# A strip of 32 array columns for each head in self-attention's product with the values

## The chip, the cores and the metric

The kernel runs on one core of a Trainium2 chip. Its time is the device time of one execution in microseconds (us), on that core. The core has TensorE (PE in the profile, with its weight loads listed apart as PEld), VectorE (DVE), ScalarE (ACT), GpSimd (POOL) and SyncE (SP), which each run their own list of instructions in order and wait for one another by semaphores. Products are written to eight banks of PSUM, everything else lies in SBUF or in device memory.

## The reference

One decoder layer on 32 sequences of 112 tokens, 256 wide. All inputs are float32.

```
x = x + attn(layernorm(x))                 # 16 heads of 16
x = x + xattn(layernorm(x), ctx, mask)     # 4 query heads of 64, one key/value head, 375 context rows
x = x + ffn(layernorm(x))                  # 8 experts, each token goes to the best of them

def attn(x):
    q, k, v = (x @ Wq.T, x @ Wk.T, x @ Wv.T)          # each split in 16 heads of 16
    energy = einsum('nhqd,nhkd->nhqk', q, k)
    attn = softmax(energy / sqrt(16))
    return einsum('nhql,nhld->nhqd', attn, v)          # the product that is changed
```

## The kernel before

The program has two parts. A loop goes over the 32 sequences (b) and does self-attention, cross-attention and the choice of the expert; the tokens go out to device memory sorted by expert. After it 35 tiles of 128 sorted tokens go through the experts (lines 672 to 696). The change touches the loop alone.

The loop is a pipeline written out by hand. In one turn i of `iteration` TensorE works on five sequences at once, in an order that is fixed in the code: N = i+2 (layernorm turned), S = i+1 (scores of self-attention), C = i (values of self-attention, keys of cross-attention), L = i-1 (cross-attention), R = i-2 and Q = i-3 (choice of the expert). The other engines have their own fixed lists for a turn. An instruction that needs another engine's result waits for that engine's semaphore and everything behind it on its own engine waits too.

The part that is changed, for sequence C. `prob` holds the exponentials of the scores, not yet divided, as [112 keys, 16 heads, 112 queries], from ScalarE (line 793, two halves of 8 heads). `v1` holds the values of each head, 16 columns, and a column of ones, 17 in all. `self_pv` (line 522) multiplies, with `v1` as the weights and `prob` as the moving operand, so a head's result is 17 rows (16 values and the sum of the exponentials) by 112 queries, in float32. Six heads (PH) share one block of 102 rows (PR) and 112 columns in bank 5, and three blocks (PG) hold the 16 heads, the last with four. A head's weights are 102 columns wide: its own 17, at the place that is the head's in its block, and zeros. The products of six heads are added up in the bank, so each head's rows get its own result and zeros from the others. The weights overlap in `v1_flat`, where `v_places` finds a head's columns.

`self_pv` runs in two calls of 8 heads, one for each half of the exponentials. Between them stand the second half of cross-attention's scores for the maximum (`cross_max`, line 492) and two small counts (`router_count`, lines 582 and 583). Behind them come the queries and keys of the next sequence (`qk`, line 447). Then `pv_turn` (line 407, a helper that all transposes share) turns the three blocks, which ScalarE has copied to SBUF in the meantime (`pvT_copy`, line 728), into [112 queries, 16 x 17] in bank 5. VectorE divides the values by the sums and adds them to x (`self_out`, lines 1027 to 1032). Then come cross-attention's scores (`cross_exp`, line 510), which wait for POOL's diagonal of maxima (line 1321), which waits for VectorE's maximum of `cross_max` (line 1021).

ScalarE puts the values into `v1` (`v_copy`, line 760) in three instructions, one for each block. The zeros and ones in `v1` are written once, before the loop (lines 1149 to 1152).

One more place is used below: `router_red` (line 572), which has 16 columns of weights, stands between `out_proj` (line 557) and a product of self-attention's scores (line 501). Each float32 product shows in the trace as two weight loads and two passes, a bfloat16 product as one of each.

Of the kernel before, what the change touches and what calls it, by code (L numbers as in the profile page):

```python
# [25 lines left out]
ACT = mybir.ActivationFunctionType  # L26
AX = mybir.AxisListType

P = 128
B, T, D = 32, 112, 256  # L30
# [3 lines left out]
H, HD = 16, 16  # L34
# [11 lines left out]
WE = 2 * KC * F  # L46
EARLY = 5 * WE
SELF = 6144
PH = 6
PG = -(-H // PH)  # L50
PR = PH * (HD + 1)
R = GD + 1


# [29 lines left out]
def decoder(nc, a, out):  # L84
    with ExitStack() as ctx:
# [74 lines left out]
        xn = carve(T, [D])  # L160
        xnT = carve(P, [KC, T])
        kT = carve(P, [KC, T])
        v1_flat = carve(T, [(H + 1) * PR])
        v1 = v1_flat[:, 0:H * PR].rearrange("p (h r) -> p h r", h=H)
        pvT = carve(PR, [PG, T])
        kxT = carve(R, [S])
        qxT = carve(R, [G * T])
        vx = carve(KP, [KT, R])
# [39 lines left out]
        prob = over(T, H * T).rearrange("p (h t) -> p h t", h=H)  # L208
# [47 lines left out]
        out_ps = b5[0:T, 0:D]  # L256
        qk_ps = b6[:, 0:4 * T].rearrange("p (k t) -> p k t", k=4)
        v_ps = b6[0:T, 0:D]
        pvT_ps = b5[0:PR, 0:PG * T].rearrange("p (g t) -> p g t", g=PG)
        pv_ps = b5[0:T, 0:H * (HD + 1)].rearrange("p (h r) -> p h r", h=H)  # L260
        kv_ps = b7[0:KP, 0:KT * 2 * GD].rearrange("p (k n) -> p k n", k=KT)
        kxT_ps = b7[0:GD, 0:S]
        x3T_ps = b7[:, 0:KC * T].rearrange("p (k t) -> p k t", k=KC)
# [33 lines left out]
            s(n)  # L297
        Z = S_
        block = ctx.enter_context(nc.Block())

        def v_places(g, heads, n):

            step = PR + HD + 1
            first = PH * g * PR
            return v1_flat[:, first:first + heads * step].rearrange("p (h s) -> p h s", s=step)[:, :, 0:n]

        def plain(eng):

# [95 lines left out]
        def _(pe):  # L404
            def turn(dst, src, rows, cols):
                plain(pe)
                return pe.transpose(dst, src, ident[0:rows, 0:rows])  # L407
# [106 lines left out]
            def self_pv(b, c):  # L514


                pe.wait_ge(Z["act_v"], b + 1)
                if not isinstance(b, int) or b > 1:
                    pe.wait_ge(Z["dve_x2"], b - 1)
                pe.wait_ge(Z["act_sexp"], KC * b + c + 1)  # L520
                for h in range(HC * c, HC * c + HC):
                    mm = pe.matmul(pvT_ps[:, h // PH, :], v1[:, h, :], prob[:, h, :],  # L522
                                   start=(h % PH == 0), stop=(h % PH == PH - 1 or h == H - 1))
                if c == KC - 1:
                    mm.then_inc(Z["pe_pv"], 1)

            def pv_turn(b):
                pe.wait_ge(Z["act_pvT"], b + 1)
                for g in range(PG):
                    rows = min(H - PH * g, PH) * (HD + 1)  # L530
                    mm = turn(b5[0:T, PR * g:PR * g + rows], pvT[0:rows, g, :], rows, T)
                mm.then_inc(Z["pe_pvT"], 1)

            def cross_pv(b, C_on):
# [190 lines left out]
        def _(act):  # L725
# [29 lines left out]
            def v_copy(b):  # L755
                act.wait_ge(Z["pe_v"], b + 1)
                act.wait_ge(Z["pe_pv"], b)
                for g in range(PG):
                    heads = min(H - PH * g, PH)
                    v = act.activation(v_places(g, heads, HD), v_ps[:, PH * HD * g:PH * HD * g + HD * heads]  # L760
                                       .rearrange("p (h d) -> p h d", h=heads), ACT.Copy)
                v.then_inc(Z["act_v"], 1)

            def pvT_copy(b):
                act.wait_ge(Z["pe_pv"], b + 1)
# [177 lines left out]
        def _(dve):  # L943
# [198 lines left out]
            def link(ins):  # L1142

                step[0] += 1
                ins.then_inc(Z["c_setup"], 1)
                dve.wait_ge(Z["c_setup"], step[0])

            dve.memset(ones[:], 1.0)
            link(dve.memset(v1_flat, 0.0))
            for g in range(PG):  # L1150
                heads = min(H - PH * g, PH)
                dve.memset(v_places(g, heads, HD + 1)[:, :, HD:HD + 1], 1.0)
            dve.memset(vx[:, :, GD:R], 1.0)
            dve.memset(neghalf[:], -0.5)
            dve.memset(ones_f[:], 1.0)
# [294 lines left out]
```

## Time and profile before

| | |
|---|---|
| median of 3 runs | 1069.91 us (1068.71 to 1071.03) |
| span of the profiled execution | 1070.0 us |
| TensorE busy | 1004.2 us (94%) |
| VectorE busy | 548.0 us (51%) |
| ScalarE busy | 497.5 us (47%) |
| GpSimd busy | 286.4 us (27%) |

The median is over three runs. The profile is of one execution, whose own time is shown as its span, from the first to the last instruction. Busy time of TensorE counts each product from its start until its result is written, and products follow one another before that, so the durations of products overlap; the distance between two starts tells how long TensorE was held. Line numbers are those of the kernel before.

### The profile page before, as it was taken

To read this page: it belongs to the slowest core of one execution; us is meant where nothing else is said; L and a number is where in the kernel's file an instruction comes from. 1 tells how busy PE (TensorE), PEld (TensorE's weight loads), DVE (VectorE), ACT (ScalarE), POOL (GpSimd) and SP (SyncE) were. 2 spreads that over 40 slices of the span, in tenths; PEclk is the share of its full clock that TensorE was granted. 3 is DMA by queue.
4 is the path that set the end of the run, shared out by engine and by line. 5 is a ranking of instruction groups with operands and counts; after the bars stand their busy time and mean duration, and the time that the engine had idled before them with its cause. 6 is when DMAs were issued, how large, how long until landed. Compare 5 with 4: busy or idle time off the path is not lost.

```text
span 1070.0 us, 23425 instructions
## 1 busy us (share of the span) xinstructions
PE 1004.2 (94%) x6554; PEld 779.2 (73%) x6555; DVE 548.0 (51%) x1589; ACT 497.5 (47%) x1476; POOL 286.4 (27%) x466
## 2 busy tenths in 40 slices
PE   4899999999999999999999999998639999999994
PEld 3677677777677777677777777775239999999994
DVE  3567666667666766676766666665311111111110
ACT  1345544545544545544455544454114545554451
POOL 2223323323323323323233323222101122122121
PEclk9999999999999999999999999999559999999998
DMA  4222232222232222221111111143031111111110
GB/s 132 71 67 63 64 91 69 70 76 61 65 94 63 70 76 61 75 86 50 46 52 42 59 43 50 56 156 137 17 108 46 47 56 48 50 55 45 54 51 12
DMA packets 30489, 70.45 MB, mean 66 GB/s; under 512 B 4978, under 2 KB 13697, under 8 KB 30210
## 3 DMA queue, kind: packets, MB, share of 16 engines
q1 hardware_dynamic: 23874, 53.43, 16.5%
q0 software_dynamic: 6016, 15.68, 4.6%
q10 hardware_dynamic: 576, 1.05, 0.3%
q8 instruction: 12, 0.20, 0.1%
q14 instruction: 11, 0.09, 0.0%
HBM read 56.72 MB, written 14.32 MB: 66 GB/s over the span
## 4 chain that ended last, share of the span: by engine, by line
PE 91%; issue 1%; DVE 1%; DMA 1%; ACT 1%; SPq 1%; POOL 0%; POOLq 0%; ACTq 0%; DVEq 0%
PE pair L685 12%; PE bank L696 11%; PE pair L501 9%; PE bank L522 9%; PE pair L510 7%; PE bank L539 7%; PE bank L407 6%; PE bank L447 5%; PE bank L416 4%; PE bank L460 3%; PE bank L557 3%; PE bank L454 2%; PE pair L474 2%; PE pair L492 2%; PE pair L502 2%; PE pair L511 2%
## 5 line engine op out<-in xcount | busy, mean ns | idle before, releaser
L728 ACT ACTIVATE arena<-bank 128x224 f32<-128x224 f32 (+5 forms) x355 | 136.1, 404 | 316.6 <-PE bank L407 94.6
L685 PEld LDWEIGHTS pair<-arena 128*128 128x128 f32 x1120 | 134.7, 197 | 6.2 <-issue 4.5
L685 PE MATMUL pair<-arena 128*128 128x128 f32 x1120 | 135.1, 280 | 3.9 <-ACT arena L728 3.9
L696 PE MATMUL bank<-mem,arena 128*128 x560 | 126.8, 379 | 0.4 <-ACT arena L922 0.4
L1312 POOL TENSOR_SCALAR_AFFINE_SELECT mem<-arena 112x896 bf16<-112x896 f32 x64 | 64.7, 1011 | 221.9 <-DVE arena L1013 194.6
L501 PE MATMUL pair<-mem,arena 128*112 128x448 f32 x256 | 119.9, 549 | 0.0
L696 PEld LDWEIGHTS bank<-mem,arena 128*128 128x128 f32 x560 | 103.7, 190 | 13.6 <-issue 0.6
L522 PE MATMUL bank<-mem,arena 112*102 112x112 f32 x1024 | 110.3, 261 | 0.2 <-DVE arena L1176 0.2
L407 PE MATMUL bank<-ident,arena 112*128 112x112 f32 (+5 forms) x704 | 92.4, 254 | 16.3 <-DVE arena L954 12.0
L922 ACT ACTIVATE arena<-pair,arena 128x128 f32<-128x128 f32 x280 | 76.0, 384 | 60.3 <-PE bank L696 58.5
L522 PEld LDWEIGHTS bank<-mem,arena 112*102 112x102 f32 x1024 | 102.7, 168 | 0.5 <-DVE arena L1176 0.4
L407 PEld LDWEIGHTS bank<-ident,arena 112*128 112x128 f32 (+5 forms) x704 | 71.1, 130 | 42.8 <-issue 33.3
L510 PE MATMUL pair<-arena 65*125 65x448 f32 x192 | 91.9, 560 | 2.7 <-POOL neg_diagx L1321 2.7
L1386 POOL DMA_INDIRECT out_x<-out_row,out_token x35 | 34.7, 992 | 213.2 <-DVE out_token L1258 207.0
L1249 DVE COPY arena<-mem 128x1024 f32 x35 | 24.4, 696 | 120.5 <-PE pair L685 118.9
L1013 DVE TENSOR_REDUCE arena<-pair 112x8 f32<-112x896 f32 x64 | 69.4, 1086 | 28.8 <-PE pair L474 28.7
L793 ACT ACTIVATE mem<-pair 112x896 f32<-112x896 f32 x64 | 58.0, 907 | 56.1 <-PE pair L502 56.1
L539 PE MATMUL bank<-probx,arena 125*65 125x448 f32 x192 | 79.0, 547 | 0.6 <-ACT probx L805 0.6
L805 ACT ACTIVATE probx<-pair 125x448 f32<-125x448 f32 x96 | 52.2, 543 | 58.6 <-PE pair L511 58.6
L1257 DVE SCALAR_TENSOR_TENSOR out_row<-bank,arena 128x256 f32<-128x256 f32 x35 | 16.9, 484 | 115.2 <-PE bank L696 110.6
L987 DVE TENSOR_TENSOR mem<-bank,misc 128x896 f32<-128x896 f32 x64 | 69.5, 1088 | 0.1
L447 PE MATMUL bank<-arena,mem 128*128 128x112 f32 x512 | 64.2, 280 | 1.8 <-ACT arena L728 1.8
(141 smaller groups left out, 1576.6 us busy)
## 6 DMA issues: line engine op xcount, KB each, us to landing
arena<-in_ctx SPq DMA_DIRECT2D x32, 375.0 KB
ctxT<-in_ctxT SPq DMA_DIRECT2D x32, 375.0 KB, 3.0
mem<-in_w SPq DMA_DIRECT2D x20, 512.0 KB, 6.4
mem<-in_w SPq DMA_DIRECT2D x2, 3072.0 KB, 12.3
arena<-sorted_x POOLq DMA_DIRECT2D x35, 129.0 KB, 2.4
arena<-sorted_x SPq DMA_DIRECT2D x35, 128.0 KB, 2.1
mem<-in_x SPq DMA_DIRECT2D x32, 112.0 KB, 5.7
sorted_x<-pad SPq DMA_DIRECT2D x5, 257.0 KB, 3.8
```

Source lines behind the costliest of these rows:

```text
L407: return pe.transpose(dst, src, ident[0:rows, 0:rows])
L447: mm = pe.matmul(qk_ps[:, o, :], wqk[:, c, P * o:P * o + P], xnT[:, c, :], start=(c == 0), stop=(c == KC - 1))
L501: pe.matmul(dst, kT[:, c, :], qexp[c][:, 4 * n:4 * n + 4, :], start=True, stop=False)
L510: pe.matmul(dst, kxT[:, KP * t:KP * t + KP], qxT[:, :], start=True, stop=False)
L522: mm = pe.matmul(pvT_ps[:, h // PH, :], v1[:, h, :], prob[:, h, :], start=(h % PH == 0), stop=(h % PH == PH - 1 or h == H - 1))
L539: mm = pe.matmul(pvxT_ps, vx[:, t, :], probx[:, t, :], start=(t == 0), stop=(t == KT - 1))
L685: mm = pe.matmul(hT_ps[odd][:, k, :], w1_now[:, c, P * k:P * k + P], xsT[:, c, :], start=(c == 0), stop=(c == KC - 1))
L696: mm = pe.matmul(y_ps, hidT[:, k, :], w2[:, e, FC + k, :], start=False, stop=(k == FC - 1))
L728: return act.activation(dst, src, ACT.Copy)
L922: g = act.activation(hidT[:, k, :], hT_ps[odd][:, k, :], ACT.Gelu, bias=b1_now[:, k:k + 1])
L987: dve.tensor_tensor(qexp[c], qk_ps[:, c, :].unsqueeze(1).to_broadcast([P, HC, T]), head_of.unsqueeze(2).to_broadcast([P, HC, T]), ALU.mult)\
L1013: dve.tensor_reduce(nm[:, HC * c:HC * c + HC].rearrange("p (a h) -> p a h", a=2), U[c][0:T, :, 0:4 * T].rearrange("p a (h t) -> p a h t", ...
```

## The change

Each head gets 32 columns of weights of its own: its 16 values, the ones, and 15 zeros. Heads h, h+1, h+2, h+3 write to rows 0 to 31, 32 to 63, 64 to 95 and 96 to 127 of bank 5, so each uses its own strip of 32 of the array's 128 columns. Nothing is added up in the bank any more: each product is on its own. Four heads (PH) share a block, now of 128 rows, and there are four blocks (PG). `pv_turn` turns four blocks of 128 rows; the turned result has 32 columns a head in place of 17. ScalarE puts the values into `v1` in one instruction, and copies a result of 128x448 where it was 102x336. `v_places` is gone.

```diff
-PH = 6
-PG = -(-H // PH)
-PR = PH * (HD + 1)
+PR = 32
+PH = P // PR
+PG = H // PH
...
-        v1_flat = carve(T, [(H + 1) * PR])
-        v1 = v1_flat[:, 0:H * PR].rearrange("p (h r) -> p h r", h=H)
-        pvT = carve(PR, [PG, T])
+        v1 = carve(T, [H, PR])
+        pvT = carve(P, [PG, T])
...
-        pvT_ps = b5[0:PR, 0:PG * T].rearrange("p (g t) -> p g t", g=PG)
-        pv_ps = b5[0:T, 0:H * (HD + 1)].rearrange("p (h r) -> p h r", h=H)
+        pvT_ps = b5[:, 0:PG * T].rearrange("p (g t) -> p g t", g=PG)
+        pv_ps = b5[0:T, 0:H * PR].rearrange("p (h r) -> p h r", h=H)
...
                 for h in range(HC * c, HC * c + HC):
-                    mm = pe.matmul(pvT_ps[:, h // PH, :], v1[:, h, :], prob[:, h, :],
-                                   start=(h % PH == 0), stop=(h % PH == PH - 1 or h == H - 1))
+                    rows = slice(PR * (h % PH), PR * (h % PH) + PR)
+                    mm = pe.matmul(pvT_ps[rows, h // PH, :], v1[:, h, :], prob[:, h, :], start=True, stop=True)
...
                 for g in range(PG):
-                    rows = min(H - PH * g, PH) * (HD + 1)
-                    mm = turn(b5[0:T, PR * g:PR * g + rows], pvT[0:rows, g, :], rows, T)
+                    mm = turn(b5[0:T, P * g:P * g + P], pvT[:, g, :], P, T)
...
-                for g in range(PG):
-                    heads = min(H - PH * g, PH)
-                    v = act.activation(v_places(g, heads, HD), v_ps[:, PH * HD * g:PH * HD * g + HD * heads]
-                                       .rearrange("p (h d) -> p h d", h=heads), ACT.Copy)
-                v.then_inc(Z["act_v"], 1)
+                copy(v1[:, :, 0:HD], v_ps.rearrange("p (h d) -> p h d", h=H)).then_inc(Z["act_v"], 1)
...
-            link(dve.memset(v1_flat, 0.0))
-            for g in range(PG):
-                heads = min(H - PH * g, PH)
-                dve.memset(v_places(g, heads, HD + 1)[:, :, HD:HD + 1], 1.0)
+            link(dve.memset(v1, 0.0))
+            dve.memset(v1[:, :, HD:HD + 1], 1.0)
```

TensorE's order in a turn of the loop, before, around the product (line 522) and the turn back (line 407, 112x102 and 112x68):

```order
L492 MATMUL pair<-arena 112x375 x2
L407 MATMUL bank<-ident,arena 128x112 x2
L522 MATMUL bank<-mem,arena 102x112 x8
L492 MATMUL pair<-arena 112x375 x2
L582 MATMUL bank<-onehot,tri 112x8
L583 MATMUL bank<-onehot,ones 112x8
L522 MATMUL bank<-mem,arena 102x112 x8
L447 MATMUL bank<-arena,mem 128x112 x8
L407 MATMUL bank<-ident,arena 112x102 x2
L407 MATMUL bank<-ident,arena 112x68
L510 MATMUL pair<-arena 125x448
```

The same place in the changed kernel, where the product is line 516, the transposes line 400 and the others have moved by 6 to 8 lines:

```order
L485 MATMUL pair<-arena 112x375 x2
L400 MATMUL bank<-ident,arena 128x112 x2
L516 MATMUL bank<-mem,arena 32x112 x8
L485 MATMUL pair<-arena 112x375 x2
L574 MATMUL bank<-onehot,tri 112x8
L575 MATMUL bank<-onehot,ones 112x8
L516 MATMUL bank<-mem,arena 32x112 x8
L440 MATMUL bank<-arena,mem 128x112 x8
L400 MATMUL bank<-ident,arena 112x128 x4
L503 MATMUL pair<-arena 125x448
```

No group has moved. The product writes 32 rows a head in place of 102, and the turn back is four instructions of 128 columns in place of three.

## Rows read from the trace of the kernel before

**Rows 1.** The page: busy time, granted clock in 40 slices, chain that ended last.

```profile
PE 1004.2 (94%) x6554; PEld 779.2 (73%) x6555; DVE 548.0 (51%) x1589; ACT 497.5 (47%) x1476; POOL 286.4 (27%) x466
...
PEclk9999999999999999999999999999559999999998
...
PE 91%; issue 1%; DVE 1%; DMA 1%; ACT 1%; SPq 1%; POOL 0%; POOLq 0%; ACTq 0%; DVEq 0%
PE pair L685 12%; PE bank L696 11%; PE pair L501 9%; PE bank L522 9%; PE pair L510 7%; PE bank L539 7%; PE bank L407 6%; PE bank L447 5%; PE bank L416 4%; PE bank L460 3%; PE bank L557 3%; PE bank L454 2%; PE pair L474 2%; PE pair L492 2%; PE pair L502 2%; PE pair L511 2%
```

**Rows 2.** Windows: stretch, length, busy us by engine, granted clock, DMA share, GB/s.

```profile
94.30:709.00 614.70, 613.94 (x4025) 444.14 (x4025) 416.49 (x1220) 307.64 (x918) 193.81 (x325) 1.00 0.22 66
```

**Rows 3.** Timeline of TensorE, 480 to 516: start, us, operation, count, idle before.

```profile
481.15 1.95 PE L447 MATMUL bank<-arena,mem 128*128 128x112 f32 x16
...
500.37 1.70 PE L522 MATMUL bank<-mem,arena 112*102 112x112 f32 x16
501.90 0.50 PE L492 MATMUL pair<-arena 65*112 65x375 bf16 x2
502.25 0.17 PE L582 MATMUL bank<-onehot,tri 112*112 112x8 bf16 x1
502.27 0.19 PE L583 MATMUL bank<-onehot,ones 112*112 112x8 bf16 x1
502.33 1.76 PE L522 MATMUL bank<-mem,arena 112*102 112x112 f32 x16
503.92 1.95 PE L447 MATMUL bank<-arena,mem 128*128 128x112 f32 x16
505.71 0.40 PE L407 MATMUL bank<-ident,arena 102*112 102x102 f32 x3
505.95 0.96 PE L510 MATMUL pair<-arena 65*125 65x448 f32 x2
```

**Rows 4.** Groups by form: weights, moving operand, count, busy us, mean ns.

```profile
L522 PE MATMUL bank<-mem,arena 112*102 112x112 f32 x1024 | 110.3, 261 | 0.2 <-DVE arena L1176 0.2
...
L572 PE MATMUL bank<-arena 128*16 128x112 f32 x128 | 18.7, 269 | 0.4 <-ACT arena L728 0.4
...
L572 PEld LDWEIGHTS bank<-arena 128*16 128x16 f32 x128 | 10.0, 98 | 12.0 <-issue 11.0 <-ACT arena L728 0.8
```

**Rows 5.** Timeline of TensorE around the 16-column product, same columns.

```profile
492.37 1.03 PE L454 MATMUL bank<-mem,arena 128*112 128x256 f32 x4
493.23 1.03 PE L407 MATMUL bank<-ident,arena 112*64 112x112 f32 x8
...
495.99 1.03 PE L557 MATMUL bank<-wo,arena 128*112 128x256 f32 x4
496.94 0.56 PE L572 MATMUL bank<-arena 128*16 128x112 f32 x4
497.43 1.00 PE L501 MATMUL pair<-mem,arena 128*112 128x448 f32 x2
...
498.47 0.92 PE L501 MATMUL pair<-mem,arena 128*112 128x448 f32 x2
```

**Rows 6.** Timelines of ScalarE, VectorE and POOL, 499.7 to 523.2, same columns.

```profile
499.61 0.92 ACT L793 ACTIVATE mem<-pair 112x896 f32<-112x896 f32 x1 [1.82 <-PE pair L502]
...
504.12 0.45 ACT L728 ACTIVATE arena<-bank 102x336 f32<-102x336 f32 x1 [2.60 <-PE bank L522]
...
513.63 0.55 ACT L728 ACTIVATE arena<-bank 65x448 f32<-65x448 f32 x1
...
500.96 0.23 DVE L1060 TENSOR_SCALAR onehot<-misc,best 112x8 bf16<-112x8 f32 x1
...
506.14 0.26 DVE L1027 RECIPROCAL arena<-bank 112x16 f32<-112x16 f32 x1 [0.42 <-PE bank L407]
...
513.21 1.09 DVE L1013 TENSOR_REDUCE arena<-pair 112x8 f32<-112x896 f32 x1 [0.94 <-PE pair L474]
...
503.82 0.59 POOL L1321 TENSOR_SCALAR_AFFINE_SELECT neg_diagx<-arena 112x448 bf16<-112x448 f32 x1 [4.40 <-DVE arena L1021]
```

More of the change, by code:

```diff
@@ L299, in decoder @@
         block = ctx.enter_context(nc.Block())
[L301 to L305, printed above, removed]
         def plain(eng):
```

## The prediction, made before the changed kernel had run

> **What bounds the kernel now.** I read the page first: TensorE is busy 94% of the span with the granted clock at 9 tenths or more in nearly every slice, and the chain that ended last is 91% TensorE, with line 522, the product this change rewrites, at 9% of the whole span [rows 1]. A busy TensorE in this profile includes the tail of each instruction, so I then asked for stretches: over 94.3 to 709.0 us, the loop proper, TensorE is idle for 0.76 of 614.7 us, while VectorE works for 68% of it and ScalarE for 50%, and the clock is 1.00 (the upper of its two levels, 2.4 GHz) [rows 2]. So there the loop lasts as long as TensorE's own stream of instructions. Last I laid one turn out in order of time [rows 3]: line 447 starts at 481.15 and again at 503.92, so a turn takes 22.77 us, and the stretch above holds 614.7/22.77 = 27 of the 32 turns. The forms of the products are in [rows 4]. What a changed instruction is worth is thus read from the distance between starts on TensorE, and other engines matter only where they become late.
>
> **What goes away.** An fp32 product is two passes: 8 heads show as 16 instructions. Eight heads take from 500.37 to 501.90 = 1.53 us, 0.096 us a pass, two such groups a turn, 3.06 us [rows 3]. All of it lies on the path.
>
> **What replaces it.** The same 32 passes a turn, each with 32 weight columns in place of 102 and the same 112 moving columns. Alone, a pass gets no cheaper: line 572 has 16 weight columns and takes (0.56 - 0.27)/3 = 0.10 us a pass [rows 4, 5]. The gain can only come from passes in different strips at once. Instructions start in program order, and the two passes of one head use one strip, so the second must follow the first by 0.096 us; but the next head's first pass is in another strip and could start beside the second pass of the head before. A head then costs 0.096 us plus a start interval d, and eight heads 7 x (0.096 + d) + 2 x 0.096. For d no row shows two passes side by side: its bounds are 0 and the smallest distance between two starts in these rows, lines 582 and 583, 0.02 us as printed, up to 0.03 before rounding [rows 3]. That row is of two passes that share the whole array, which the strips would not, so I do not take the upper end but the middle, 0.015. Eight heads: 0.78 + 0.19 = 0.97 us; two groups 1.94; gain 3.06 - 1.94 = 1.12 us a turn (0.91 at d = 0.03, 1.33 at 0).
>
> The Trainium skill, TensorE: Matmul & The Clock Gate, section Part 3: Packing small matmuls — row/col tiling, says that products in different column strips run side by side with starts about 4 ns apart. By 4 ns the eight heads would be 0.89 us and the whole forecast about 1054. No run here shows it yet.
>
> **What the change of width costs.** Line 572 is the only narrow product in the loop of before, and it pays on both sides [rows 5]. Four passes of 256 columns last 0.86 us from first start to next group where nothing narrow follows (492.37 to 493.23), but 0.95 us before line 572 (495.99 to 496.94): 0.09. Its own four passes then last 0.49 us, against 4 x 0.096 = 0.38: 0.10 more. And the next product with full-width weights, line 501, lasts 1.00 us from 497.43, where the same product lasts 0.92 at 498.47: 0.08, which I read as its weights being loaded late, since nothing could be loaded ahead. That is 0.27 us for going in and out once. The change puts two narrow groups into a turn, between full-width neighbours on both sides, so 0.54 us a turn (bounds: 0.4, if loading late is free behind line 492, whose bf16 weights are short; 0.6, if the 128-column weights of line 447 cost more than the 112 of line 501). All on the path.
>
> **The turn back (line 407).** Three transposes of 102, 102 and 68 columns, 272 in all, from 505.71 to 505.95 = 0.24 us [rows 3], become four of 128, 512 in all. At 0.24/272 us a column that is 0.45 us: 0.21 us more a turn, on the path (0.19 if a fixed part of each instruction does not grow).
>
> **What lies beside other work.** ScalarE's copy of the result grows from 102x336 to 128x448: 0.45 to about 0.55 us, the time of a 65x448 copy. It ended at 504.57 and TensorE came for it at 505.71, after the work of line 447, which stays: 1.1 us of cover become 1.0 [rows 3, 6]. Should that cover go, the cost is 0.1 us a turn. The three copies of the values on ScalarE become one and a memset before the loop gets shorter; ScalarE waits for TensorE in every turn, so I count nothing. VectorE's division reads the same number of elements in wider steps: nothing.
>
> **Which wait could come late.** TensorE will reach everything behind the first group about 0.3 us earlier and everything behind the second 0.6 us earlier (half the gain less half the switching, once and twice). Line 492 at 501.90 needs the exponentials that ended at 500.53: margin 1.37. Line 582 at 502.25 needs the choice that ended at 501.19: 1.06. Line 510 at 505.95 needs POOL's diagonal from 504.41: 1.54, less 0.4 [rows 3, 6]. VectorE waits 0.42 us for the turn back, then 0.94 us for line 474; if it is late at the first, it makes that up before the second [rows 6]. No margin goes, so I count the sum in full.
>
> **The sum.** -1.12 + 0.54 + 0.21 = -0.37 us a turn (-0.16 to -0.58 with d alone). The pipeline's first turn has least on TensorE and most to wait for, so I count 31 of 32: -11.5 us. The profiled execution has a span of 1070.0 us; no other time of it is shown, and the median of the runs is 1069.91, the same. Forecast 1070 - 11.5 = 1058.5 us; its own range is 1048 (d = 0 and switching at 0.4: -0.72 a turn) to 1067 (d = 0.03 and switching at 0.6: -0.10).
>
> **Rivals.**
> *The strips do not overlap.* If each pass holds the whole engine whichever strip it uses, the gain of 1.12 is nil and 0.54 + 0.21 = 0.75 us a turn is left: +23 us, 1093, slower. For it: no row here shows two passes side by side, and line 572 shows that a narrow pass is as long as a wide one. Against it: nothing in the rows; it decides the sign as soon as the overlap saves less than 0.75 of 3.06 us a turn. 0.15.
>
> *All four strips fill.* If a head's waiting second pass does not hold back the next head's first, only a strip's own order counts: two heads, four passes, 0.38 us, with the starts and one more pass about 0.5 us for eight heads. Gain 2.0 to 2.1, net 1.3 us a turn, -40 us: 1030. For it: eight heads in four strips allow it. Against it: starts in the trace keep program order throughout, and at -1.3 us line 510's margin of 1.54 is nearly used. 0.18.
>
> *Weights are loaded alone.* If a strip's weights cannot be loaded while another strip works, each of 32 passes adds its load: 32/112 of the late load of 0.08 us above, 0.023 us, 0.7 us a turn on top of the first rival's 0.75: +46 us, 1116. Line 572 speaks against it: a load of it is listed with 98 ns and a whole pass takes no more than 0.10 us, so the loads must lie beside its own passes [rows 4, 5]. 0.04.
>
> The Trainium skill, TensorE: Matmul & The Clock Gate, section Part 3: Packing small matmuls — row/col tiling, has a sentence that would cause this: weight loads overlap running products only where the row group differs, and the four strips share all rows. The passes of line 572, in one row group, do not bear it out.
>
> *It cancels.* A start interval above 0.03 us or dearer switching leaves nothing of the 0.37: 1068 to 1072. 0.05.
>
> **How the numbers follow.** Forecast 0.58, all four strips 0.18, no overlap 0.15, loads alone 0.04, cancelled 0.05. The range leaves out the two slow rivals (0.19): from 1028, the four-strip case with a little to spare, to 1076, where the forecast would come out with d and switching at their dear ends (1067) and a new wait of 0.3 us a turn (9 us) on top. One measurement of this kernel tells 0.2%, about 2 us, from nothing. Faster: 0.58 + 0.18 = 0.76; same 0.05; slower 0.19.
>
> **What the profile after would show.** Right: between the start of the narrow group and of the next one 1.0 to 1.1 us instead of 1.53 (0.97 and 0.09), starts within it alternating between about 0.1 us and a few ns; two extra gaps of 0.09 us at each group's edges; 0.45 us for the four transposes; a turn of 22.4 us in place of 22.8; no new wait. Wrong: equal steps of 0.096 us (no overlap, turn 23.5 us); steps of far less than 0.1 us for both passes (four strips, turn 21.4 us); or a wait of TensorE on line 510 or 582 that was not there; or a granted clock under 1.00 inside the loop.

## The result, and the profile after

| | before | after |
|---|---|---|
| median of 4 runs, us | 1070.47 (1068.71 to 1073.43) | 1029.38 (1028.59 to 1029.87) |
| ratio to before, 95% interval | | 0.9617 (0.9602 to 0.9632) |
| span of the profiled execution, us | 1070.0 | 1028.3 |
| one turn of the loop, us | 22.77 | 21.33 |

The change takes 41 us away; the forecast was 11.5. The time lies inside the range of 1028 to 1076, but on the place of the rival "All four strips fill" (1030, given 0.18), not on that of the forecast (1058.5).

The page of after, for [rows 1]: busy time, the chain that ended last.

```profile
PE 962.5 (94%) x6586; PEld 713.6 (69%) x6587; DVE 541.5 (53%) x1587; ACT 496.8 (48%) x1412; POOL 280.7 (27%) x466
...
PE pair L677 13%; PE bank L688 12%; PE pair L494 10%; PE pair L503 8%; PE bank L531 7%; PE bank L400 7%; PE bank L440 6%; PE bank L409 4%; PE bank L453 4%; PE bank L516 3%; PE bank L549 3%; PE bank L447 3%; PE pair L485 3%; PE pair L467 3%; PE pair L495 2%; PE pair L504 2%
```

Lines have moved: the product, 522 before, is 516 now; the transposes 400, `cross_exp` 503, `qk` 440, `cross_max` 485. The product went from 9% of the chain to 3%. TensorE is still the chain, and within the loop it still has no gap, as the windows view of after shows in answer to [rows 2] (stretch, length, busy us by engine, granted clock):

```profile
94.30:640.00 545.70, 545.01 (x3823) 365.82 (x3821) 388.10 (x1145) 291.80 (x823) 177.33 (x306) 1.00 0.22 69
```

Busy 545.01 of 545.70 us at a clock of 1.00: what became shorter is TensorE's own stream. The timeline of TensorE in after, for [rows 3] (start, us from first start to last end, operation, count):

```profile
468.54 0.36 PE L569 MATMUL bank<-arena 16*112 16x8 f32 x2
...
469.21 0.35 PE L400 MATMUL bank<-ident,arena 112*128 112x112 f32 x2
469.50 0.59 PE L516 MATMUL bank<-mem,arena 112*32 112x112 f32 x16
470.02 0.54 PE L485 MATMUL pair<-arena 65*112 65x375 bf16 x2
470.40 0.17 PE L574 MATMUL bank<-onehot,tri 112*112 112x8 bf16 x1
470.43 0.19 PE L575 MATMUL bank<-onehot,ones 112*112 112x8 bf16 x1
470.55 0.59 PE L516 MATMUL bank<-mem,arena 112*32 112x112 f32 x16
471.07 2.04 PE L440 MATMUL bank<-arena,mem 128*128 128x112 f32 x16
472.95 0.60 PE L400 MATMUL bank<-ident,arena 128*112 128x128 f32 x4
473.50 1.02 PE L503 MATMUL pair<-arena 65*125 65x448 f32 x2
```

Two lines of before from the same place, ahead of those of [rows 3]: the router's second product (577, now 569) and the transposes ahead of the product.

```profile
499.50 0.36 PE L577 MATMUL bank<-arena 16*112 16x8 f32 x2
...
500.18 0.36 PE L407 MATMUL bank<-ident,arena 112*128 112x112 f32 x2
```

From the start of a group of eight heads to the next operation it is now 470.02 - 469.50 = 0.52 us, where [rows 3] had 501.90 - 500.37 = 1.53. Within the group, two narrow windows of the same view show how the passes start:

```profile
469.50 0.30 PE L516 MATMUL bank<-mem,arena 112*32 112x112 f32 x4
...
469.50 0.40 PE L516 MATMUL bank<-mem,arena 112*32 112x112 f32 x8
```

The first row is cut at 469.53: four passes have started within 0.03 us. The second is cut at 469.65: four more, and the row is 0.10 us longer. The starts behind these rows are, in ns from the first: 0, 6, 13, 20, then 120, 126, 133, 140, then 216 to 236, then 311 to 331. Passes start in fours, about 7 ns apart within a four, and the later fours follow each other by 0.096 us, the length of one pass in [rows 3] (the second comes after 0.12). The forecast had twos.

The answers to [rows 6], timelines of after (columns as above), ScalarE first:

```profile
471.21 0.54 ACT L720 ACTIVATE arena<-bank 128x448 f32<-128x448 f32 x1 [0.65 <-PE bank L516]
```

VectorE, with `apply3`'s line 942 and the maximum of line 1009:

```profile
470.14 0.41 DVE L942 TENSOR_SCALAR arena<-mem,arena 112x256 f32 x1
...
470.94 1.78 DVE L1009 TENSOR_REDUCE arena<-pair 112x2 f32<-112x750 f32 x2 [0.27 <-issue]
```

POOL, the diagonal made from that maximum:

```profile
472.86 0.59 POOL L1307 TENSOR_SCALAR_AFFINE_SELECT neg_diagx<-arena 112x448 bf16<-112x448 f32 x1 [4.39 <-DVE arena L1009]
```

The copy takes 0.54 us, where about 0.55 was worked out. VectorE's wait of 0.42 us for the turn back (its line 1015 now, at 474.69) is gone, and POOL's diagonal ends at 473.45, 0.05 us ahead of TensorE's line 503 at 473.50; in [rows 3, 6] 1.54 us lay between the two. VectorE's way to that diagonal starts with the result of the router's second product: from the start of this product to the end of the diagonal it is 4.91 us in both kernels (499.50 to 504.41 and 468.54 to 473.45). TensorE went from there to line 510 in 6.45 us and now gets to line 503 in 4.96. That margin was the last, as the view by source shows for the line, of before (510) and of after (503): idle of TensorE by releaser, us in total, times.

```profile
  POOL neg_diagx L1321: 5.5, 2
```

The same row of after:

```profile
  POOL neg_diagx L1307: 13.0, 31
```

Where the 41.7 us of the span went: from the first start of the product to the last, 28.4 to 731.3 before and 27.4 to 683.9 after (view by source, second row of each line):

```profile
L522 PE MATMUL bank<-mem,arena x1024: 257/259/342, 28.4 to 731.3; 112*102 112x112 f32 x171
```

and of after

```profile
L516 PE MATMUL bank<-mem,arena x1024: 259/259/284, 27.4 to 683.9; 112*32 112x112 f32 x171
```

That is 702.9 against 656.5: -46.4. From the first turn's product to the last turn's (727.83 before, 682.40 after) it is -44.5, 31 turns of -1.44, and the last turn's own product, from its first start to its last, gives -1.9. The first start is 1.0 earlier, in one profile of each, not followed up. After the last start there are 338.7 us before and 344.4 after: +5.7 are given back. In the last turn no `qk` follows the product. So the wait for ScalarE's copy stands open, as it did before (0.76 us after, 0.63 before), and now the wait for POOL's diagonal too. Timeline of TensorE in after:

```profile
684.93 0.62 PE L400 MATMUL bank<-ident,arena 128*112 128x128 f32 x4 [0.76 <-ACT arena L720]
686.24 1.02 PE L503 MATMUL pair<-arena 65*125 65x448 f32 x2 [0.69 <-POOL neg_diagx L1307]
...
696.10 0.36 PE L400 MATMUL bank<-ident,arena 112*128 112x112 f32 x2
```

Windows view of two stretches in it, the granted clock in the third number from the end:

```profile
687.30:690.40 3.10, 3.10 (x7) 1.48 (x6) 1.40 (x4) 1.09 (x2) 1.92 (x3) 0.58 1.01 433
690.40:696.00 5.60, 5.60 (x19) 3.68 (x19) 1.05 (x4) 1.26 (x4) 0.00 (x0) 0.62 0.78 272
```

The same piece of work before, in the timeline:

```profile
732.43 0.96 PE L510 MATMUL pair<-arena 65*125 65x448 f32 x2
...
738.89 0.36 PE L407 MATMUL bank<-ident,arena 112*128 112x112 f32 x2
```

and in the windows view:

```profile
734.40:738.80 4.40, 4.40 (x22) 2.63 (x21) 1.65 (x6) 1.81 (x5) 0.76 (x2) 1.00 0.87 373
```

From line 503 to line 400 it is 9.86 us after and 6.46 before: 3.4 us, with a mean granted clock of 0.58 and 0.62 where before it was 1.00. These means hide one stretch at the lower of the two levels, 1.2 GHz: 687.80 to 694.60 alone shows 0.50. Ahead of the fall TensorE had stood idle for 0.76 and 0.69 us within 2.1 us. From the last start of the product to line 503 it is 2.3 us against 1.1, another 1.2. The last 1.1 of the 5.7 come later and are not placed.

### The profile page after: what moved, and what is told of

It is laid out like the page before. It is cut to its first block, busy times and chain, and to the rows that moved or that the text cites. A ratio compares the mean times of both kernels' runs of the same rounds, so it can differ in the third digit from the quotient of the medians.

```text
span 1028.3 us, 23423 instructions
## 1 busy us (share of the span) xinstructions
PE 962.5 (94%) x6586; PEld 713.6 (69%) x6587; DVE 541.5 (53%) x1587; ACT 496.8 (48%) x1412; POOL 280.7 (27%) x466
## 4 chain that ended last, share of the span: by engine, by line
PE 91%; issue 1%; DVE 1%; DMA 1%; ACT 1%; SPq 1%; POOL 0%; ACTq 0%; DVEq 0%; POOLq 0%
PE pair L677 13%; PE bank L688 12%; PE pair L494 10%; PE pair L503 8%; PE bank L531 7%; PE bank L400 7%; PE bank L440 6%; PE bank L409 4%; PE bank L453 4%; PE bank L516 3%; PE bank L549 3%; PE bank L447 3%; PE pair L485 3%; PE pair L467 3%; PE pair L495 2%; PE pair L504 2%
## 5 line engine op out<-in xcount | busy, mean ns | idle before, releaser
L720 ACT ACTIVATE arena<-bank 128x224 f32<-128x224 f32 (+7 forms) x387 | 147.6, 406 | 265.4 <-PE bank L400 95.6
L400 PE MATMUL bank<-ident,arena 112*128 112x112 f32 (+4 forms) x736 | 99.0, 260 | 15.5 <-DVE arena L942 12.1
L400 PEld LDWEIGHTS bank<-ident,arena 112*128 112x128 f32 (+4 forms) x736 | 75.5, 131 | 42.3 <-issue 32.8
L503 PE MATMUL pair<-arena 65*125 65x448 f32 x192 | 94.3, 573 | 3.8 <-POOL neg_diagx L1307 3.7
L440 PE MATMUL bank<-arena,mem 128*128 128x112 f32 x512 | 66.8, 285 | 1.8 <-ACT arena L720 1.8
L440 PEld LDWEIGHTS bank<-arena,mem 128*128 128x128 f32 x512 | 61.1, 196 | 7.4 <-issue 5.3
L1009 DVE TENSOR_REDUCE arena<-pair 112x2 f32<-112x750 f32 x64 | 57.1, 933 | 9.7 <-issue 6.7
```

The lines of the kernel that those rows point to most:

```text
L440: mm = pe.matmul(qk_ps[:, o, :], wqk[:, c, P * o:P * o + P], xnT[:, c, :], start=(c == 0), stop=(c == KC - 1))
L503: pe.matmul(dst, kxT[:, KP * t:KP * t + KP], qxT[:, :], start=True, stop=False)
L720: return act.activation(dst, src, ACT.Copy)
```

## The experiments

Theory A: a strip works through its own passes in order, and a pass whose strip is free starts past a head that waits. Theory B: passes start in the order in which they are given, and this order merely happens to have the first passes of four heads ahead of their second ones. Theory C: starts keep the order of the heads, each head's two passes next to each other (the prediction's step). Each ratio below is to before, with its interval, from four executions or more unless said.

**Heads of one strip next to each other.** The order 0, 4, 1, 5, 2, 6, 3, 7 puts four passes of one strip in a row.

```
-                for h in range(HC * c, HC * c + HC):
+                for h in (HC * c + n // 2 + PH * (n % 2) for n in range(HC)):
```

> The changed kernel with the heads of a call in another order: 0, 4, 1, 5, 2, 6, 3, 7, so that two heads of the same strip follow each other; nothing else differs. Theory A, a pass that waits for its strip holds back nothing but its own strip: each strip still has four passes to do, eight heads last 0.52 us from the first start to the next group as in the changed kernel, and the time stays at 1029 us (within 2). Theory B, passes start in the order they are given, and that order merely happens to have four first passes ahead of four second ones: the second head of each pair now waits 0.096 us in its strip and holds back all behind it, eight heads last about 1.0 us, 0.9 us more a turn less the wait of 0.2 us that this would cover, so 1050 us (1045 to 1056). Theory C, the strict order of the prediction, which the changed kernel's profile already speaks against: four passes of one strip after one another, then the next strip, 1.3 us for eight heads, 1070 us.

Measured: 1028.23 us, 0.9599 (0.9574 to 0.9625), a turn of 21.32. Timeline of TensorE, first cut at 470.35, then whole:

```profile
470.30 0.32 PE L516 MATMUL bank<-mem,arena 112*32 112x112 f32 x4
...
470.30 0.61 PE L516 MATMUL bank<-mem,arena 112*32 112x112 f32 x16
470.84 0.55 PE L485 MATMUL pair<-arena 65*112 65x375 bf16 x2
```

Four passes still start together, 13 to 14 ns apart instead of 7, although the second strip's first pass now stands behind four passes of the first; the group takes 0.54 us. A holds, B and C fall.

**Fewer strips.** Two strips, then one (`% 1`, `[0:32]`). Heads then write over one another's rows, so part of self-attention's values is left out of the result; the number and size of TensorE's instructions stay. `pvT` is filled once before the loop, as ScalarE's copy no longer writes all of its rows.

```
-                    rows = slice(PR * (h % PH), PR * (h % PH) + PR)
+                    rows = slice(PR * (h % 2), PR * (h % 2) + PR)
...
-                copy(pvT[:], pvT_ps).then_inc(Z["act_pvT"], 1)
+                copy(pvT[0:64], pvT_ps[0:64]).then_inc(Z["act_pvT"], 1)
...
+            dve.memset(pvT[:], 1.0)
```

> The changed kernel with the heads in two strips only (head h writes rows of strip h mod 2, over what another head wrote; the result of self-attention is left wrong by that, the number and size of all instructions stay, and ScalarE's copy takes 64 rows). If the length of the group is that of the busiest strip, eight passes of 0.096 us in place of four: 0.90 us for eight heads in place of 0.52, 0.77 us more a turn, less the wait of 0.2 us on line 503 that is covered then: +17 us, 1046 us. If the gain comes from narrow weights and not from strips side by side, nothing changes: 1029 us.

> The changed kernel with all heads in one strip (each head writes over another's rows, so self-attention's result is left wrong; instructions stay the same in number and size, and ScalarE's copy takes 32 rows). It has the width changes and the longer turn back without any overlap, which is the slow rival of the prediction: 16 passes of 0.096 to 0.10 us, 1.65 us for eight heads, 2.3 us more a turn than the changed kernel less the wait of 0.2 us: 1094 us (1088 to 1098), slower than before by 23 us. If strips side by side are not what saves time, it stays at 1029 us.

Measured: two strips 1041.24 us, 0.9727 (0.9711 to 0.9744), a turn of 21.85; one strip 1089.06, 1.018 (1.0163 to 1.0197), 23.37. Timeline of TensorE with two strips:

```profile
415.25 0.96 PE L516 MATMUL bank<-mem,arena 112*32 112x112 f32 x16
416.14 0.38 PE L485 MATMUL pair<-arena 65*112 65x375 bf16 x1
```

and with one:

```profile
418.69 1.72 PE L516 MATMUL bank<-mem,arena 112*32 112x112 f32 x16
420.34 0.38 PE L485 MATMUL pair<-arena 65*112 65x375 bf16 x1
```

Eight heads cost 0.52, 0.89 and 1.65 us in four, two and one strip: 4, 8 and 16 passes of 0.096 us in the fullest strip, and 0.11 to 0.14 around them. Each time came out 5 us below its expectation. With one strip the change is 1.8% slower than before: that is the price of the rival "The strips do not overlap", 19 us in place of the 23 it was given. It also settles that neither the narrower weights nor the sums over six heads that are no longer made in the bank shorten the group by themselves: 1.65 us, where before had 1.53.

**The wait on POOL.** VectorE makes its maximum (line 1009) behind `apply3` (line 942), and POOL's diagonal follows the maximum. Here `apply3` goes behind it.

```
                 if L_on:
                     cross_max(L)
+                if R_on:
+                    apply3(R)
...
-                if L_on:
-                    apply3(L)
```

> The changed kernel with one step of VectorE moved: the third layernorm's scaling (three instructions, 0.7 us) goes from the end of a turn to behind the maximum of cross-attention's scores in the next turn, so that maximum, POOL's diagonal and line 503 can come 0.6 us earlier. Theory: TensorE waits about 0.2 us a turn for that diagonal in the changed kernel; the wait and the late load behind it go, 0.21 us x 31 = 6.6 us, 1023 us. Rival: VectorE is late there in any case, the wait moves to another place of the turn, and the time stays at 1029 us (within 2).

> The kernel before the change with only VectorE's step moved as in e4. Theory, TensorE waited for nothing there: 1070 us, within 2 of the kernel before. If the moved step saves time by itself, whatever the product does: 1062 us.

Measured: on after 1021.34 us, 0.9542 (0.9526 to 0.9557), a turn of 21.12; the same move on before 1069.54, 0.9989 (0.9977 to 1.0001), 22.77. Timeline of TensorE with the move on after:

```profile
448.14 0.60 PE L400 MATMUL bank<-ident,arena 128*112 128x128 f32 x4
448.58 0.92 PE L503 MATMUL pair<-arena 65*125 65x448 f32 x2
```

and its idle time of line 503 by source:

```profile
  POOL neg_diagx L1307: 5.5, 5
```

The 0.55 us from line 400 to line 503 become 0.44, line 503's own 1.02 becomes 0.92, and the idle time goes back to the 5.5 us of before. So the wait was worth 0.21 us a turn, and it is one that the change brought: in before the same move finds nothing to remove. Since the four transposes take 0.44 us without it, the turn back costs 0.44 - 0.24 = +0.20.

**One narrow group in a turn in place of two.** On top of the last, `self_pv(C, 1)` goes directly behind `self_pv(C, 0)`:

```
+                if C_on:
+                    self_pv(C, 1)
                 if L_on:
                     cross_max(L, 1, C_on)
                 if Q_on:
                     router_count(Q)
-                if C_on:
-                    self_pv(C, 1)
```

> The kernel of e4 with the two halves of the product next to each other on TensorE: the second stands before the second half of cross-attention's scores and the counts. One going in and out of the narrow strips a turn is left of two. Theory, the width change has a price of its own: one gap of 0.09 us out, one of 0.07 to 0.1 in, and a late load of 0.04 to 0.09 go, 0.15 to 0.25 us a turn, 5 to 8 us of the 1021 of e4: 1013 to 1017 us. Rival, the gaps are the drain of the products' own tails that something else would show anyway: 1021 us. Second rival: line 485 comes 0.4 us later, POOL's diagonal with it, and TensorE waits for that again: 1021 us or more.

Measured: 1016.42 us, 0.9491 (0.9471 to 0.9511), a turn of 21.04: 0.08 less, not 0.15 to 0.25. That the time lies in the expected range is luck: 31 turns of 0.08 are 2.5 of the 4.9 us. The rest is not in the turn, and executions of this one kernel go from 1014.17 us, with a mean granted clock of 0.973, to 1019.67, with 0.965. Timeline of TensorE:

```profile
463.42 0.97 PE L516 MATMUL bank<-mem,arena 112*32 112x112 f32 x32
464.33 0.55 PE L485 MATMUL pair<-arena 65*112 65x375 bf16 x2
...
466.64 0.60 PE L400 MATMUL bank<-ident,arena 128*112 128x128 f32 x4
467.13 1.02 PE L503 MATMUL pair<-arena 65*125 65x448 f32 x2
```

Sixteen heads take 0.91 us, where two groups took 0.52 + 0.52. But the wait on the diagonal is back in part (0.49 and 1.02). The diagonal itself is no later: it ends 4.61 us after the start of the router's product (462.46 to 467.07), as with the later `apply3` alone (4.62), but TensorE now covers that way in 4.67 us, where it took 4.85. So the joined halves use up the margin that the moved `apply3` had made.

**The router's products at full width.** The same switch of width stands in the router (line 572 before, [rows 5]). Here its weights are filled up with zeros to 128 columns, on top of the later `apply3`:

```
-        wred = carve(P, [KC, HD])
-        wgT = carve(HD, [E])
+        wred = carve(P, [KC, P])
+        wgT = carve(P, [E])
...
-        redT = carve(HD, [T])
+        redT = carve(P, [T])
...
+            link(dve.memset(wgT[:], 0.0))
+            dve.memset(wred[:, :, HD:P], 0.0)
```

> The kernel of e4 with the router's two products made full: its 16 weight columns are filled up to 128 with zeros, and the 16 rows of the second product to 128 with zeros, so that no narrow product but the values' is left in the loop. Theory, what the router's neighbours pay is the change of width (0.27 us around the 16-column product, 0.09 to 0.2 around the 16-row one) and not the size of its own work: four passes of 0.112 us with 128 columns in place of 0.098 cost 0.06 us more, 0.3 to 0.4 us a turn are saved, 9 to 12 us of the 1021 of e4: 1009 to 1012 us. Rival, the narrow products cost what they do for other reasons (short operands, waits): 1021 us or, with the longer loads, 1023.

Measured: 1003.52 us, 0.9378 (0.9363 to 0.9393), a turn of 20.63: 0.49 us less, more than the 0.3 to 0.4 expected, and 18 us in place of 9 to 12. No version has a lower median. Timeline of TensorE in after:

```profile
486.36 1.03 PE L549 MATMUL bank<-wo,arena 128*112 128x256 f32 x4
487.31 0.56 PE L564 MATMUL bank<-arena 128*16 128x112 f32 x4
487.80 1.00 PE L494 MATMUL pair<-mem,arena 128*112 128x448 f32 x2
```

and with the wide router:

```profile
472.81 1.03 PE L549 MATMUL bank<-wo,arena 128*112 128x256 f32 x4
473.68 0.59 PE L564 MATMUL bank<-arena 128*128 128x112 f32 x4
474.11 0.92 PE L494 MATMUL pair<-mem,arena 128*112 128x448 f32 x2
```

Line 549 to line 564: 0.95 becomes 0.87; line 564 itself, to the next start, 0.49 becomes 0.43; line 494 after it 1.00 becomes 0.92; and line 569, whose 16 rows are a second change of shape, 0.29 (489.87 to 490.16) becomes 0.13 (476.00 to 476.13). These four make 0.38 us. Another 0.09 comes ahead of line 569, where the line before it (495) holds TensorE for 0.19 (475.81 to 476.00) in place of 0.28 (489.59 to 489.87). Eight times the weight columns, and every one of the five is shorter. Of the 17.8 us the turns are 15.2; the rest lies outside the turns.

**All three together.**

> e4, e5 and e6 together: layernorm's scaling later, the halves next to each other, the router full. If the three are independent, 1021 - 6 - 11 = 1004 us (1000 to 1008). Rival: the chain from the router's result over VectorE and POOL to line 503 takes over as TensorE gets shorter, and the sum is not reached: 1008 to 1014 us.

Measured, five executions: 1004.45 us, 0.9397 (0.938 to 0.9413), a turn of 20.62. The number is the expected sum, by luck: the wide router alone had already given 18 in place of 11 us, and the joined halves give nothing on top of it (1003.52 and 1004.45, intervals that overlap). The mechanism is the rival's. Timeline of TensorE:

```profile
480.01 0.60 PE L400 MATMUL bank<-ident,arena 128*112 128x128 f32 x4
480.58 1.02 PE L503 MATMUL pair<-arena 65*125 65x448 f32 x2
```

The wait on the diagonal is whole again (0.57 and 1.02) and eats what the joined halves give. Again the diagonal is not later but TensorE earlier: it ends 4.53 us after the start of the router's product here and 4.52 in the run with the wide router alone. So the reason for the next run, that the diagonal waits for line 485, is not what the traces show.

**The halves joined behind the counts.** To leave `cross_max` early, the joined group goes behind it; this stands on the wide router.

```
-                if C_on:
-                    self_pv(C, 0)
                 if L_on:
                     cross_max(L, 1, C_on)
                 if Q_on:
                     router_count(Q)
                 if C_on:
+                    self_pv(C, 0)
                     self_pv(C, 1)
```

> The kernel of e7 with both halves of the product behind the scores of line 485 and the counts, so that VectorE's maximum and POOL's diagonal get their start early again and the halves still stand together. Theory, in e7 line 503 waits for the diagonal because line 485 came later: here it does not, and a width change less than in e6 saves 0.15 to 0.2 us a turn, against a wait of line 485 for the second half of the exponentials of up to 0.4 us, since half a group less stands ahead of it: 999 to 1006 us, about the same as e6 and e7 (1003.5 and 1004.5). If it comes out under 999, the wait is not there.

Measured: 1018.24 us, 0.9506 (0.9484 to 0.9527), a turn of 21.09, 0.46 us worse than the wide router alone. Timeline of TensorE:

```profile
465.63 0.54 PE L485 MATMUL pair<-arena 65*112 65x375 bf16 x2 [0.32 <-ACT mem L781]
```

A miss: the first half had stood between two calls of `cross_max`, and its time was the cover for ScalarE's exponentials of line 781, which free the second call's banks. Without it TensorE waits there, 0.32 of the 0.46 us.

**Who orders the passes.** Is the order by fours made when the program is built, or on the chip? First, an empty instruction between heads (`plain(pe)` ahead of each product):

> The changed kernel with an empty instruction on TensorE's list ahead of each of the 16 heads' products, which nothing is joined with or moved across when the program is made. Theory, the engine itself lets a pass of a free strip start ahead of an earlier pass that waits for its own strip: still four starts together, eight heads 0.5 to 0.6 us to the next group, 1029 to 1033 us. Rival, the passes had been put in that order when the program was made: now both passes of a head stand together, each head adds 0.1 us, eight heads last about 1.0 us, 1047 us (1042 to 1052).

Measured: 1028.13 us, 0.96 (0.9581 to 0.962). Inconclusive: nothing of the added instructions is to be seen in the trace between the heads, so the run does not show that anything stood there. Second, every head but the last of a group raises a semaphore, which only its second pass can do:

```
+                    if h % HC != HC - 1:
+                        mm.then_inc(Z["pe_head"], 1)
```

> The changed kernel in which every head's product raises a semaphore of its own when it is done, so that the trace shows which of the 16 passes are second passes. Theory, each strip does its own passes in order and strips do not wait for one another: the first four passes that start together carry no mark, the next four do, and so on; time 1029 us, at most 2 more for the marks. Rival, the four that start together are first and second passes of two heads: two of the first four carry a mark.

Measured, one execution: 1027.8 us. The starts of one group's passes in us, with a + where the record raises the semaphore:

```
469.469   469.476   469.482   469.489
469.589+  469.596+  469.602+  469.609+
469.685   469.691   469.698   469.705
469.781+  469.787+  469.794+  469.801
```

Four first passes, then their four second passes: heads 2 to 4 start ahead of the second pass of head 1. Third, real waits, already fulfilled, between the heads:

```
+                    if h % HC:
+                        pe.wait_ge(Z["act_v"], b + 1)
+                        pe.wait_ge(Z["act_xT"], b + 1)
+                        pe.wait_ge(Z["act_kT"], b + 1)
```

> As e11, and each head but the first of a call also waits for three semaphores that have long been raised, which puts a waiting instruction of TensorE's own list between the heads that no pass may be moved across when the program is made. Theory, the engine lets passes of free strips start ahead of waiting ones: still mostly four starts together and groups well under 0.97 us, with up to 0.05 to 0.1 us a head for the extra instructions, if TensorE's list runs no further ahead than that: 1029 to 1045 us. Rival, the order was made with the program: both passes of a head stand together, 0.1 us a head and more, 1.0 us for eight heads, 1047 us and up, and marks alternate between unmarked and marked within a head.

Measured: 1034.09 us, 0.9655 (0.9635 to 0.9675), a turn of 21.61. Timeline of TensorE, both groups of a turn (the product is line 520 here):

```profile
476.58 0.59 PE L520 MATMUL bank<-mem,arena 112*32 112x112 f32 x16
477.11 0.55 PE L485 MATMUL pair<-arena 65*112 65x375 bf16 x2
...
477.64 1.08 PE L520 MATMUL bank<-mem,arena 112*32 112x112 f32 x16
478.65 0.36 PE L440 MATMUL bank<-arena,mem 128*128 128x112 f32 x1
```

In the first group four still start together across the waits (0.53 us); the records of its waits all lie ahead of its first pass, from 475.13 to 476.06. In the second the records lie among the passes, 0.126 us apart; they set the pace, and passes come in twos: 1.01 us. Both groups are made by the same code, with the waits between the heads on TensorE's list, and yet start in two different orders. So the order by fours was not written on the list; it is made on the chip, and it needs several heads issued ahead. Which part of TensorE makes it these runs don't show.

## Why the prediction was right in direction and wrong in size

Point by point, us a turn:

| step | predicted | measured |
|---|---|---|
| 32 passes, without switching | -1.12 | -2.21 |
| change of width | +0.54 (0.4 to 0.6) | +0.41 |
| turn back, four transposes | +0.21 | +0.20 |
| new waits | 0 | +0.17 |
| sum | -0.37 | -1.43 |

- **What bounds the kernel: right.** Busy 545.01 of 545.70 us, clock 1.00; the turn fell by what TensorE's stream lost.
- **The step that failed** is this one: "Instructions start in program order, and the two passes of one head use one strip, so the second must follow the first by 0.096 us; but the next head's first pass is in another strip and could start beside the second pass of the head before. A head then costs 0.096 us plus a start interval d." That starts keep the order was taken from a trace in which every product used all columns or the same ones, and so could not show otherwise. Measured: the fours start 0.12, 0.096 and 0.095 us apart, with the starts inside the last four 0.33 us from the first pass to the last, and one pass of 0.096 more: 0.43 us in place of 0.97. Two groups 0.85, gain 3.06 - 0.85 = 2.21. The start interval, on which the forecast's own range was built, came out inside its bounds (0.007 us, where 0.015 was taken) and hardly mattered. The measured time lies in the stated range only because the range was stretched to this rival's place. The rival that only a strip's own order counts had 0.5 us and -1.3 a turn, and is what the marked heads show.
- **Change of width: right, high by 0.13.** The forecast had 0.27 for each group: 0.09 going in, 0.10 behind the group's own passes, 0.08 for late weights. The first group pays 0.23: 0.10 going in (line 400 to 516: 0.29, where before has 0.19, 500.18 to 500.37), 0.09 behind its passes (0.52 - 0.43), 0.04 for late weights (line 485: 0.54 against 0.50). The second pays 0.18: 0.09 behind its passes, 0.09 for late weights (line 440: 2.04 against 1.95), and on balance nothing going in. There it is 0.12 from line 575 against 0.06, but before paid the same 0.06 inside its second group (1.59 to the next operation against 1.53 for the first, [rows 3]), which the prediction's 3.06 leaves out. So the second way in and the load behind line 485 were put too high; what follows a group's own passes came out as forecast. For line 572 itself, filling up its weights gave 0.08 + 0.06 + 0.08 = 0.22 of the 0.27 back.
- **Turn back: right,** shown by the run with the later `apply3`.
- **Waits: wrong.** "No margin goes" would by the same margins have held for the forecast's turn (argued, not run), and did not hold for the turn that came. The margin of line 503 was 1.54 us less what TensorE gains between the router's second product and line 503 (6.45 us before, 4.96 with the wait), since VectorE's and POOL's work between the two stays 4.91 us long; the rival's text has it "nearly used", and it was used up: +0.17 (0.11 of start, 0.06 of late weights; 0.21 by the run that takes it away). The margins of lines 485 and 574 held.
- **Count of turns: close.** The first turn, which was left out, gains 1.43 us like the others (from its product to the next one's 18.33 before, 16.90 after), and the last turn's own product gives 1.9. The drain gives 5.7 back, of which 3.4 at the lower clock; the forecast had put nothing there. The span fell by 41.7, where 31 turns of -1.43 are 44.3.
- **Why the clock falls there is open.** It looks like the effect of the two waits, 0.76 and 0.69 us, but other runs speak against that. With the later `apply3` the second wait is only 0.28 us, and the clock still falls to 0.50 (681.10 to 687.80); with the wide router on top, the same 0.76 and 0.28 us stand at the same place, and it stays at 1.00 (664.00 to 683.00). In the profiles with the fall 342 to 345 us follow the last start of the product, in those of four strips without it 336 to 342; the three with the wide router are among the latter.
- **The rivals.** "The strips do not overlap" would have been right about its price, as one strip shows. "Weights are loaded alone" fell: with four strips in use the passes come 0.096 us apart per strip, so the loads lie beside the passes of other strips in the same rows. The Trainium skill, TensorE: Matmul & The Clock Gate, section Part 3: Packing small matmuls — row/col tiling, has a sentence by which loads overlap running products only where the row group differs; these rows, all of one row group, differ from that sentence, though not from the background weight buffer that the section also allows. The same section of the Trainium skill has products in different column strips start about 4 ns apart: 7 ns here. And the Trainium skill holds there that products start strictly in order; the marked heads, whose second to fourth start at 469.476 to 469.489 ahead of the first one's second pass at 469.589, differ from it, and the measurement decides.

## What to carry to other kernels

Of small products in column strips, count the passes in the fullest strip and multiply by the time of one (0.11 to 0.14 us come on top here); the order of heads in the program mattered nothing here (1028 against 1029 us), so long as TensorE's list runs ahead. A change of array width cost 0.04 to 0.10 us at most of its edges in this loop, so a narrow product among wide ones can be made cheaper by filling its weights up with zeros (0.49 us a turn here, a third of what the change itself gave). When the bounding engine gains more than a microsecond a turn, look at the smallest margin on it with the whole of the gain, rivals' gains too. Count such a margin from the product that sets the other engine going. Then look for the idle engine's work that can be put in another order before the wait comes.

## What the runs showed of the hardware that was not expected

- An fp32 product of 112 columns is two passes of 0.096 us, and in four column strips the first passes of four heads start 7 ns apart, ahead of second passes that belong to earlier heads. With four passes of a strip standing ahead of the next strip's first, it is 13 to 14 ns.
- A group lasts as long as the passes of its fullest strip, and 0.11 to 0.14 us: 0.52, 0.89 and 1.65 us for eight heads in four, two and one strip.
- A fulfilled wait between two products costs nothing in the first group of a turn, and 0.126 us a head (three waits) in the second, where the records of the waits lie among the passes.
- The granted clock fell to 0.50 from 687.80 to 694.60 at the loop's end, with TensorE busy throughout. Idle stretches of 0.76 and 0.69 us lay ahead; behind 0.76 and 0.28 us it fell in one kernel and stayed at 1.00 in another.
